# Step lengths of the order search: durations replaced by the time each engine is taken

## What was changed

Only the numbers in the table change. Lengths on ACT and DVE go from about the duration of an instruction to the distance between the starts of two that follow each other directly; three lengths on PE change in one task. `HOP`, the needs of the tasks and the search stay as they are, and the search is run anew, so the order differs. The instructions themselves stay the same. The core of the diff (the other kinds are changed in the same manner):

```diff
-    "xt": [("pe", 0.52, (), (0,), ()), ("act", 0.65, (0,), (), ()), ("dve", 0.75, (1,), (), (0,))],
-    "a_proj": [("pe", 0.8, (), (0,), ()), ("pe", 0.74, (), (1,), ()), ("act", 0.72, (0,), (), (0,)), ("act", 0.72, (1,), (), (1,))],
-    "a_v": [("pe", 0.86, (), (0,), ()), ("act", 0.62, (0,), (), (0,))],
+    "xt": [("pe", 0.52, (), (0,), ()), ("act", 0.5, (0,), (), ()), ("dve", 0.62, (1,), (), (0,))],
+    "a_proj": [("pe", 0.8, (), (0,), ()), ("pe", 0.74, (), (1,), ()), ("act", 0.62, (0,), (), (0,)), ("act", 0.62, (1,), (), (1,))],
+    "a_v": [("pe", 0.86, (), (0,), ()), ("act", 0.5, (0,), (), (0,))],
...
-    "a_st": both([1.28, 1.28, 0.64]) + [("act", us, (b // 2,), (), (b,)) for b, us in enumerate((0.72, 0.6, 0.6, 0.6, 0.4, 0.4))],
+    "a_st": both([1.35, 1.28, 0.67]) + [("act", us, (b // 2,), (), (b,)) for b, us in enumerate((0.5, 0.5, 0.5, 0.5, 0.28, 0.28))],
...
-    "f_q": [("pe", 0.89, (), (0,), ()), ("act", 0.62, (0,), (), ()), ("dve", 1.55, (1,), (), (0,)), ("dve", 0.7, (), (), ()),
-            ("dve", 0.7, (), (), ()), ("pool", 2.45, (3,), (), ()), ("pool", 1.05, (4,), (), ())],
+    "f_q": [("pe", 0.89, (), (0,), ()), ("act", 0.5, (0,), (), ()), ("dve", 1.28, (1,), (), (0,)), ("dve", 0.6, (), (), ()),
+            ("dve", 0.6, (), (), ()), ("pool", 2.45, (3,), (), ()), ("pool", 1.05, (4,), (), ())],
...
-    "f_neg": [("pe", 0.25, (), (0,), ()), ("act", 0.62, (0,), (), (0,))],
-    "f_st": both([1.35]) + [("act", 0.62, (0,), (), (b,)) for b in range(2)],
+    "f_neg": [("pe", 0.25, (), (0,), ()), ("act", 0.5, (0,), (), (0,))],
+    "f_st": both([1.35]) + [("act", 0.5, (0,), (), (b,)) for b in range(2)],
```

More of the change, by code:

```diff
@@ L67 @@
     "norm": [("sp", 4.0, (), (), ()), ("dve", 2.0, (0,), (), ()), ("pool", 1.0, (1,), (), ()), ("dve", 1.4, (2,), (), ())],
-    "xt": [("pe", 0.52, (), (0,), ()), ("act", 0.65, (0,), (), ()), ("dve", 0.75, (1,), (), (0,))],
-    "a_proj": [("pe", 0.8, (), (0,), ()), ("pe", 0.74, (), (1,), ()), ("act", 0.72, (0,), (), (0,)), ("act", 0.72, (1,), (), (1,))],
-    "a_v": [("pe", 0.86, (), (0,), ()), ("act", 0.62, (0,), (), (0,))],
-    "a_max": both([0.22, 0.18, 0.24]) + [("dve", us, (b // 2,), (), (b,)) for b, us in enumerate((0.74, 0.74, 0.52, 0.52, 0.62, 0.62))],
@@ L72 @@
-    "a_neg": [("pe", 0.23, (), (0,), ()), ("act", 0.62, (0,), (), (0,))],
-    "a_st": both([1.28, 1.28, 0.64]) + [("act", us, (b // 2,), (), (b,)) for b, us in enumerate((0.72, 0.6, 0.6, 0.6, 0.4, 0.4))],
+    "xt": [("pe", 0.52, (), (0,), ()), ("act", 0.5, (0,), (), ()), ("dve", 0.62, (1,), (), (0,))],
+    "a_proj": [("pe", 0.8, (), (0,), ()), ("pe", 0.74, (), (1,), ()), ("act", 0.62, (0,), (), (0,)), ("act", 0.62, (1,), (), (1,))],
+    "a_v": [("pe", 0.86, (), (0,), ()), ("act", 0.5, (0,), (), (0,))],
@@ L74 @@
+    "a_max": both([0.22, 0.18, 0.24]) + [("dve", us, (b // 2,), (), (b,)) for b, us in enumerate((0.61, 0.64, 0.53, 0.53, 0.66, 0.66))],
+    "a_neg": [("pe", 0.23, (), (0,), ()), ("act", 0.5, (0,), (), (0,))],
+    "a_st": both([1.35, 1.28, 0.67]) + [("act", us, (b // 2,), (), (b,)) for b, us in enumerate((0.5, 0.5, 0.5, 0.5, 0.28, 0.28))],
     "a_pv": [("pe", 1.22, (), (0,), ()), ("dve", 0.65, (0,), (), (0,))],
-    "a_ot": [("pe", 0.46, (), (0,), ()), ("act", 0.74, (0,), (), (0,))],
-    "a_out": [("pe", 0.89, (), (0,), ()), ("dve", 0.74, (0,), (), (0,))],
+    "a_ot": [("pe", 0.46, (), (0,), ()), ("act", 0.58, (0,), (), (0,))],
@@ L77 @@
+    "a_out": [("pe", 0.89, (), (0,), ()), ("dve", 0.61, (0,), (), (0,))],
     "f_first": [("pe", 0.52, (), (0,), ()), ("act", 1.25, (0,), (), (0,))],
-    "f_q": [("pe", 0.89, (), (0,), ()), ("act", 0.62, (0,), (), ()), ("dve", 1.55, (1,), (), (0,)), ("dve", 0.7, (), (), ()),
-            ("dve", 0.7, (), (), ()), ("pool", 2.45, (3,), (), ()), ("pool", 1.05, (4,), (), ())],
-    "f_k": [("pe", 0.89, (), (0,), ()), ("act", 0.62, (0,), (), ()), ("dve", 1.55, (1,), (), (0,)), ("dve", 0.7, (), (), ()),
+    "f_q": [("pe", 0.89, (), (0,), ()), ("act", 0.5, (0,), (), ()), ("dve", 1.28, (1,), (), (0,)), ("dve", 0.6, (), (), ()),
+            ("dve", 0.6, (), (), ()), ("pool", 2.45, (3,), (), ()), ("pool", 1.05, (4,), (), ())],
@@ L81 @@
+    "f_k": [("pe", 0.89, (), (0,), ()), ("act", 0.5, (0,), (), ()), ("dve", 1.28, (1,), (), (0,)), ("dve", 0.6, (), (), ()),
             ("pool", 2.3, (3,), (), ()), ("pool", 1.25, (2,), (), ()), ("pool", 1.05, (5,), (), ())],
[L82 to L85, removed]
@@ L86 @@
-    "f_neg": [("pe", 0.25, (), (0,), ()), ("act", 0.62, (0,), (), (0,))],
-    "f_st": both([1.35]) + [("act", 0.62, (0,), (), (b,)) for b in range(2)],
+    "f_v": [("pe", 0.87, (), (0,), ()), ("act", 1.71, (0,), (), (0,))],
+    "f_qt": [("pe", 0.45, (), (0,), ()), ("act", 0.5, (0,), (), (0,))],
+    "f_kt": [("pe", 0.45, (), (0,), ()), ("act", 0.5, (0,), (), (0,))],
+    "f_max": both([0.2, 0.18]) + [("dve", 0.64, (b // 2,), (), (b,)) for b in range(4)],
+    "f_neg": [("pe", 0.25, (), (0,), ()), ("act", 0.5, (0,), (), (0,))],
@@ L88 @@
+    "f_st": both([1.35]) + [("act", 0.5, (0,), (), (b,)) for b in range(2)],
     "f_pv": [("pe", 0.64, (), (0,), ()), ("dve", 0.65, (0,), (), (0,))],
-    "f_ot": [("pe", 0.46, (), (0,), ()), ("act", 0.62, (0,), (), (0,))],
-    "f_wo": [("pe", 3.45, (), (0,), ()), ("dve", 1.45, (0,), (), (0,))],
-    "f_mean": [("pe", 0.87, (), (0,), ()), ("act", 1.25, (0,), (), (0,))],
+    "f_ot": [("pe", 0.46, (), (0,), ()), ("act", 0.5, (0,), (), (0,))],
+    "f_wo": [("pe", 3.45, (), (0,), ()), ("dve", 1.35, (0,), (), (0,))],
@@ L92 @@
+    "f_mean": [("pe", 0.87, (), (0,), ()), ("act", 1.0, (0,), (), (0,))],
     "f_var": [("pe", 0.9, (), (0,), ()), ("dve", 0.15, (0,), (), (0,)), ("pool", 0.95, (1,), (), ())],
-    "f_rep": [("pe", 1.0, (), (0,), ()), ("dve", 0.8, (0,), (), (0,)), ("act", 0.75, (1,), (), ())],
+    "f_rep": [("pe", 1.0, (), (0,), ()), ("dve", 0.67, (0,), (), (0,)), ("act", 0.64, (1,), (), ())],
     "f_gate": [("pe", 0.9, (), (k,), ()) for k in range(3)] + [("act", us, (k,), (), (k,)) for k, us in enumerate((2.0, 0.7, 0.6))],
-    "f_up": [("pe", 0.9, (), (0,), ()), ("dve", 0.78, (0,), (), (0,))],
+    "f_up": [("pe", 0.9, (), (0,), ()), ("dve", 0.66, (0,), (), (0,))],
@@ L96 @@
     "f_down": [("pe", 2.6, (), (0,), ()), ("dve", 1.55, (0,), (), (0,))],
-    "out": [("pe", 1.82, (), (0,), ()), ("dve", 0.75, (0,), (), (0,))]}
+    "out": [("pe", 1.82, (), (0,), ()), ("dve", 0.61, (0,), (), (0,))]}
 TILING = {"a_max": "rows", "a_st": "rows", "f_max": "rows", "f_st": "quarters", "a_pv": "columns", "f_pv": "columns"}
```

## The program it belongs to

```python
for l in range(DEPTH):          # DEPTH = 2, the local branch
    q, k, v = split(shift_token(x) @ wqkv[l])
    q, k = rotary_xpos(l2norm(q) * qs, l2norm(k) * ksc)
    x = x + local_attention(q, k, v) @ wo[l]
    h = layernorm(shift_token(x)) * lg + lb
    a, g = split(h @ w1[l] + b1[l])
    x = x + (a * gelu(g)) @ w2[l] + b2[l]
...
xn = layernorm(x)
return x + attention(xn, W_qkv, b_qkv, W_out, b_out) + local_transformer(xn, ...)
```

## The kernel as it stood

| what | value |
|---|---|
| median of three runs | 2985.31 us (2985.18 to 2985.89) |
| the profiled execution's own time | 2985.46 us |
| its span in the profile | 2983.6 us |
| busy PE / DVE / ACT / POOL | 95% / 67% / 57% / 34% |
| share of PE in the chain that ended last | 84% |

### Profiler output for the unedited kernel

One profiled execution on the slowest core, in us unless ns is written; L12 is line 12 of the kernel. 1 busy time (PEld: TensorE's weight loads), 2 busy tenths in 40 slices (PEclk: granted clock), 3 DMA queues, 4 the chain that ended last, 5 costly groups with the idle time before them and its releaser, 6 DMA issues.

```text
span 2983.6 us, 88168 instructions
## 1 busy us (share of the span) xinstructions
PE 2830.9 (95%) x34816; PEld 1898.3 (64%) x34816; DVE 1993.4 (67%) x6942; ACT 1695.7 (57%) x3094; POOL 1016.1 (34%) x995
## 2 busy tenths in 40 slices
PE   6999999999999999999999999999999999999986
PEld 4666566666666666666666666656666666666643
DVE  5667676666767666676766756667676776757743
ACT  5566565565556566555665655656565665656632
POOL 5134251433415143232432514334151432324331
PEclk9999999999999999999999999999999999999997
DMA  3000000000000000000000000000000000000000
GB/s 103 2 5 2 12 2 2 12 2 12 2 2 13 2 12 2 12 2 2 12 2 12 2 2 13 2 12 2 2 13 2 12 2 12 2 2 9 2 8 5
DMA packets 41711, 25.06 MB, mean 8 GB/s; under 512 B 13042, under 2 KB 40540, under 8 KB 41308
## 3 DMA queue, kind: packets, MB, share of 16 engines
q1 hardware_dynamic: 41308, 19.43, 2.3%
HBM read 14.96 MB, written 4.19 MB: 6 GB/s over the span
## 4 chain that ended last, share of the span: by engine, by line
PE 84%; DVE 5%; ACT 5%; issue 4%; POOL 2%; DMA 0%; POOLq 0%; ACTq 0%; DVEq 0%
PE bank L1130 10%; PE bank L1177 10%; PE bank L1047 7%; PE bank L1218 7%; PE bank L1203 4%; PE bank L1234 4%; PE bank L1190 3%; PE bank L1160 3%; PE bank L1223 3%; PE bank L1040 3%; PE bank L1266 3%; PE bank L1041 3%; PE bank L1042 3%; PE bank L1256 3%; PE bank L1261 3%
## 5 line engine op out<-in xcount | busy, mean ns | idle before, releaser
L901 DVE CUSTOM_DVE_ANT_0 bank<-bank,future 128x128 f32<-128x128 f32 (+3 forms) x1024 | 467.6, 528 | 102.5 <-PE bank L1089 102.2
L705 POOL TENSOR_TENSOR rnorm<-ssc,minus_half 128x8 f32<-128x8 f32 x256 | 426.5, 1666 | 21.3
L771 ACT ACTIVATE probs<-bank 128x512 f32<-128x512 f32 (+1 forms) x768 | 347.1, 532 | 149.2 <-PE bank L1139 148.4
L703 POOL TENSOR_SCALAR ssc<-ss 128x8 f32<-128x8 f32 x256 | 99.3, 388 | 973.4 <-DVE ss L961 969.9
L916 DVE CUSTOM_DVE_ANT_0 bank<-bank,band 128x192 f32<-128x192 f32 x1024 | 331.5, 396 | 120.2 <-PE bank L1107 119.3
L1130 PE MATMUL bank<-Qa,Ka 64*128 64x512 f32 (+3 forms) x2048 | 393.1, 466 | 7.9 <-ACT lprobs L778 3.0
L1177 PEld LDWEIGHTS bank<-Va,probs 128*64 128x64 f32 x10240 | 313.4, 138 | 62.8 <-issue 51.9
L1177 PE MATMUL bank<-Va,probs 128*64 128x65 f32 x10240 | 335.4, 223 | 1.8 <-ACT lprobs L778 0.8
L954 DVE TENSOR_TENSOR scratch<-bank,rope_t 128x512 f32<-128x512 f32 x256 | 176.6, 690 | 233.7 <-ACT scratch L798 203.7
L798 ACT ACTIVATE scratch<-bank 128x512 f32<-128x512 f32 x256 | 153.2, 599 | 267.6 <-PE bank L1218 194.3
L1218 PE MATMUL bank<-Lqkv,resid 128*128 128x512 f32 x512 | 274.6, 620 | 3.1 <-ACT resid L791 2.6
(11 more groups left out here) (163 smaller groups left out, 6564.8 us busy)
## 6 DMA issues: line engine op xcount, KB each, us to landing
x_res<-in_L_attn_x SPq DMA_DIRECT2D x16, 256.0 KB, 3.5
x_rows<-in_L_attn_x SPq DMA_DIRECT2D x16, 256.0 KB, 3.2
out<-yT SPq DMA_DIRECT2D x16, 256.0 KB, 2.4
Lqkv<-in_L_ffn_wqkv SPq DMA_DIRECT2D x2, 768.0 KB, 4.6
rope_t<-in_rope SPq DMA_DIRECT2D x8, 128.0 KB, 4.7
Kf<-in_L_attn_W_qkv SPq DMA_DIRECT2D x1, 768.0 KB, 7.4
Qf<-in_L_attn_W_qkv SPq DMA_DIRECT2D x1, 768.0 KB, 9.0
Lw<-in_L_ffn_w SPq DMA_DIRECT2D x2, 341.0 KB
```

What stands on the lines that cost most here:

```text
L705: g.tensor_tensor(rnorm[s][:, :], ssc[:, :], minus_half[:, :], ALU.pow).then_inc(rnorm_ready.sem, 1)
L771: psum.raise_read(a.activation(probs[j][:, at:at + n], psum.bank(i, task, (u, j))[:, 0:n], ACT.Exp, scale=float(HEAD) ** -0.5), i, task, ( ...
L901: ins = v.tensor_tensor_reduce(psum.bank(i, task, (u, j))[:, at:at + n], psum.bank(i, task, (u, j))[:, at:at + n], future[:, SEQ - n:SEQ], ...
```

## Timing with the edit

The edit saved 2.8% of the run time.

The new order takes 2902.49 us (median of four runs, 2902.36 to 2903.22) against 2985.6 us: a ratio of 0.972, 95% interval 0.9703 to 0.9737, or 83 us less. The prediction said 2975 us with a range of 2952 to 3004 us: the direction was right, the size eight times too small.

A forecast was written before the change was run, and what follows sets the result against it. The prediction took TensorE to bound the kernel, busy for 2830.9 of 2983.6 us. It counted a tenth of about 100 us of steady idle time as won: 2985 - 10 = 2975 us, with a range of 2952 to 3004 us.

The forecast's parts named there:

- PE bounds the kernel: Whole kernel: TensorE is busy for 2830.9 of 2983.6 us, and the change removes no instruction, only reorders.
- the 152.7 us of idle time: Whole kernel: TensorE's idle time, claimed to be all that any order could give back.
- the 100 us of steady idle time: Between the first 60 and last 83 us: PE idle 6.33 of 180 us, about 100 us over 2840 us.
- a little on the tail: Last 83 us, with 30.9 us of PE idle time: a small effect claimed, no size given.
- the sum: Whole kernel: 2985 us less 10 us of steady idle time gives 2975 us.
- a tenth of the steady idle time would be won: Middle of the kernel: a tenth of about 100 us of PE idle time counted as won, 10 us.
- lengths closer to what the engines do lead to better orders: Search's table: old lengths avoided ACT and DVE queues that do not exist, paying with PE waits and extra tiling changes.
- the bolder table would put PE too close behind ScalarE: PE behind ACT: one in ten of 3094 ACT instructions costs PE 0.07 us more, 22 us, giving 3007 us.
- the search scatters "by some microseconds": Search keeping only 40 courses: its result scatters by some microseconds, so a small loss by chance is possible.

The follow-up runs named there:

- the best one: Kernel after with 120 partial orders kept instead of 40, penalty weight 0.03 instead of 0.05, ScalarE delay 0.16 instead of 0.10 us: 2863.4 us, 0.9562 of the kernel before.
- the four orders found with the new lengths in force throughout: Kernel after, 2902.5 us; changed from it: ScalarE delay 0.16 us, 2916.5 us; 80 partial orders, 2879.0 us; 120 with delay 0.16 us and weight 0.03, 2863.4 us.

## Review

### Why the prediction was wrong

The main cause of the outcome is the end of the kernel. With the old lengths the search never lets local layer 0 get ahead of the attention (0.17 sequences behind it at half of the work), so that after the attention of the last sequence, at 2880 us, its whole second local layer runs alone: 103.6 us for tasks whose PE lengths add up to 45.1 us. With the new lengths layer 0 has a lead of 0.97 sequences, attention work fills PE up to 14 us before the end, and about 50 of the 83 us come from there. New lengths for the last quarter of the order alone took 48 us off, with the idle time of the steady part (200 to 2800 us) unchanged at 80 us.

- **That PE bounds the kernel and the new order acts on its idle time** was right. No instruction was added or removed, and PE's idle time fell from 152.7 to 97.4 us.
- **That only the 152.7 us of idle time could be given back** was wrong. Busy time is no floor where the clock is low: after 2880 us the clock was granted at 0.68 over 40 us, and the same matmuls counted for longer (a pair of projection matmuls 1.91 us where the clock was 0.50, against 1.02 us in the middle). The busy time fell from 2830.9 to 2803.2 us with the new order, and to 2790.6 us with the best one.
- **That the change acts on the 100 us of steady idle time, "and a little on the tail"**, is the step that failed. The tail was read as 30.9 us of idle time in the last 83, and the sum gave it nothing, without a reason. The stretch that this was read from also had a clock of 0.75 and 472 matmuls, where the middle does some 12 matmuls per us: the layer that ran alone from 2880 us on held 45.1 us of PE work and took 103.6 us, the first 38 of them behind a loop of VectorE and GpSimd, the rest at a clock of 0.82. Beside the 10 us for the steady part, the sum should have had a term of about 50 us for this.
- **That a tenth of the steady idle time would be won** was too small as well: between 200 and 2800 us it fell by 24 of 80 us, and fewer changes of tiling give an estimate of 7 us more.
- **That lengths closer to what the engines do lead to better orders** was right as a mechanism, for the table as a whole. ScalarE and VectorE lengths of 0.8 and 1.2 times the new ones took 3040 and 3251 us. VectorE's mattered most: its new lengths alone took 2920 us, ScalarE's alone 2949 us. Two longer PE lengths alone, with the others old, made the kernel slower, 3074 us, but they were not closer to the trace (3.30 us for a task that takes 3.21; 3.20 before). And the lead can be had otherwise: the old lengths with twice the penalty on streams that drift apart took 2924 us. Lengths and lead are two causes that here came with one change.
- **That the bolder table would put PE too close behind ScalarE**, the feared way to 3007 us, did not happen. PE's own waits that end with ScalarE fell from 47.4 to 26.3 us, and with 0.06 us added to each delay after ScalarE the kernel took 2916.5 us, no better than 2902.5 us.
- **That the search scatters "by some microseconds"** was too small: with the new lengths, the longer delay after ScalarE made a difference of 14 us (2902 and 2917 us; 7 by their ratios), and with old lengths one small change cost 87 us. But scatter does not explain the gain: the four orders found with the new lengths in force throughout took 2863 to 2917 us, and those with the old lengths 2985, 2965 and, with the lead forced, 2924 us. In 24 settings of the search that were replayed through its model alone the new lengths came out ahead in every one.

Why the old lengths keep layer 0 behind was not shown by a run of its own, but replays of the two orders through the search's own model show where the search went astray. By the old lengths, PE has been idle for 150 us after half of the work in the order before and for 169 us in the order after, and the search keeps what has been idle least so far. The last 3% of the work then cost 56 us of idle time in the order before and 15 us in the order after, so that even by the old lengths the order after ends earlier, at 3062 against 3073 us; the search does not see this coming. By the new lengths the order after is ahead at half of the work already, 95 against 114 us. Which lengths do it is open. The likely reason is that the old table makes VectorE fuller than it is (137 us a sequence against 124 us of busy time in 180), and the local layers' rotary steps are VectorE's. That VectorE's lengths alone bring the lead to 0.80 fits this.

### What to carry to other kernels

When an order is found by a search, feed it the time for which an engine is taken, not the duration in the trace, and check the whole table against the busy time per period: 20% off in either direction cost 138 us or more here. Replay candidate orders through the search's own model with the best lengths before running them: for 11 of the 12 further orders the model's time, less 25 us, was within 20 us of the chip's. And look at the end of the span apart from the middle: count instructions per us and read the clock there, since idle time alone hides what a lonely chain costs, and a search that goes by the idle time so far does not see it either.

### What the runs showed of the hardware

ScalarE instructions that follow each other can overlap: 0.49 us from start to start at a duration of 0.60 us in the kernel before, so 0.11 us of overlap. The Trainium skill, page "ScalarE: Activation LUTs", section "What ACT_TABLE_LOAD costs", says that back-to-back ACTIVATE instructions overlap by about 93 ns; the trace shows a little more. Not all pairs do: three copies of v at 1626.14, 1626.74 and 1627.35 us last 0.59 to 0.60 us and start 0.60 us apart. VectorE's overlap too: a product of two tensors at 1618.86 us lasts 0.69 us, and the next starts 0.60 us after it.

PE's granted clock was low where the work left to it was a chain that waits for other engines. In the kernel before it was 1.00 from 2860 to 2880 us and 0.90, 0.76, 0.58 and 0.50 in the four stretches of 10 us after that, in which PE was busy for 4.3 to 6.9 us each; it was 1.00 again from 2940 to 2950 us. In the last 100 us of the order that was found with ScalarE and VectorE lengths 1.2 times the new ones it was 0.74. In that order PE was idle for 208 of the middle 2600 us and the clock was 0.96 there as well; a matmul there counted for 83.8 ns of busy time on average, against 80.4 ns in the kernel before. The search's model, which knows no clock, said 81 us too little for it (after the 26 us that it says too much for other orders are taken off), and 17 us too little for the order with new PE lengths alone (mean clock 0.983), so in these two orders an idle PE cost more than its idle time. Not every stretch with waits is slow: in the last 31 us of the kernel after PE was busy for 22.3 us, at 1.00. Of the levels behind these means, the Trainium skill, page "TensorE: Matmul & The Clock Gate", section "What's actually happening", says that there are two, 1.2 and 2.4 GHz; a stretch at 0.50 in the kernel before agrees with the lower one (2910 to 2920 us; stretch, length, busy us of PE, PEld, DVE, ACT and POOL, granted PE clock, DMA share, GB/s):

```profile
2910.00:2920.00 10.00, 4.32 (x12) 1.95 (x10) 2.60 (x6) 3.35 (x6) 7.42 (x7) 0.50 0.00 0
```
